# Four message-passing layers on one core: the last node stage moved into the last edge layer's turns, node tiles taken in the order of their size

## The edit

- The node tiles get a rank by their number of groups, the smallest first, and their groups are laid out in that order; `rank_d` holds the tile at each rank. Rank k has all its groups in by the end of group 9(k+1) at the latest.
- In layer 3 the node stage of the tile at rank k stands in turn k + 3: both transposes, both products, and both normalisations (the second half of them a turn later). Rank 15's sum comes after the last turn. The multiplication by gamma goes from GpSimd to VectorE.
- VectorE makes layer 3's one-hots four at a time. All gather indices of layer 3 are made at once (`idx3`), and GpSimd's gathers are written out without a loop.
- The counting in `seen` goes from layer 3 to the batch-norm stage of layer 1 (288 steps on VectorE), and the degree products with it.
- Output rows are stored by a loop that reads the tile's number from a register.

```diff
 def bins(turn, k, loc, bin_of, bin_at_rank):
-    step(v.tensor_tensor_scan(gend[:, :], grp[:, :], grp[:, :], 0.0, ALU.add, ALU.bypass))
+    step(v.scalar_tensor_tensor(size_key, grp[:, :], float(NT), iota_b, ALU.mult, ALU.add))
+    step(v.tensor_tensor(rank_le, expand(size_key, 1, NT), expand(size_key, 2, NT), ALU.is_le))
+    step(v.tensor_tensor(rank_tmp, rank_le, expand(grp[:, :], 1, NT), ALU.mult))
+    step(v.tensor_reduce(gend[:, :], rank_tmp, AX.X, ALU.add))
...
+    step(v.tensor_reduce(rank_of, rank_le, AX.X, ALU.add))
+    step(v.tensor_tensor(rank_le, expand(rank_of, 1, NT), expand(iota[:, 1:NT + 1], 2, NT), ALU.is_equal))
...
-    step(v.tensor_tensor(gcmp[turn], expand(gend[:, :], 1, groups), expand(iota[:, 0:groups], 2, NT), ALU.is_le))
+    step(v.tensor_tensor(gcmp[turn], expand(rank_end, 1, groups), expand(iota[:, 0:groups], 2, NT), ALU.is_le))
+    step(v.tensor_tensor(gcmp[turn], gcmp[turn], expand(next_bin, 1, groups), ALU.mult))
...
 # GpSimd, layer 3
-gather(3, table[2], "L2_st", 16 * NT, "seg")
-for n in range(NT):
-    pool.wait_ge(sem("L3_t"), n + 1)
-    pool.tensor_tensor(t[:, :], t[:, :], gamma3, ALU.mult).then_inc(sem("L3_g"), 1)
+for T in range(ST):
+    wait(pool, sem("L3_seg"), T - H8 + 1)
+    pool.indirect_dma_start(gath[T % H8][:, :], None, table[2],
+                            bass.IndirectOffsetOnAxis(ap=idx3[:, T:T + 1], axis=0)).then_inc(sem(f"gath{T % H8}"), 16)
 # VectorE, layer 1's batch-norm stage
+def see(T, bin_of, half):
+    wait(dve, sem("L1_seen"), T - 1)
+    at = seen[:, bass.ds(bin_of, 1), P * half:P * half + P].rearrange("p o d -> p (o d)")
+    v.scalar_tensor_tensor(at, iota[:, 0:P], small[:, bass.ds(T, 1), C_LOC], at.bitcast(F32), ALU.is_equal, ALU.add)\
+        .then_inc(sem("L1_seen"), 1)
...
+    regs = bin_registers(bin_d, c, nf * per // 8, first // 8)
     for f in range(nf):
+        for r in range(per):
+            t = f * per + r
+            see(first + c * (nf * per) + t, regs[t // 2], t % 2)
         dve.wait_ge(sem(evs), c * nf + f + 1)
         v.bn_stats(...)
 # TensorE, layer 3
+def node3(i, j):
+    if isinstance(i, int) and i < 3:
+        return
+    k = i - 3
+    if j == 0:
+        own_turn3(k)                  # four transposes of the tile's own rows
+    if j == 2:
+        sum_turn3(k, 4)               # four transposes of its sums
+    if 4 <= j < 8:
+        neighbours3(k, j - 4)         # product with w_neigh, a quarter
+    if 8 <= j < 12:
+        self3(k, j - 8, 0, 7)         # product with w_self, a quarter
...
 # ScalarE, layer 3
+def edges3(i):
+    k = i - 3
+    sum_copy3(k, ranked(mybir.EngineType.Activation, rank_d, k))   # waits for L3_acc >= 9 * (k + 1)
+    own_turned3(k, 0)
+    turned3(k, 4)
+    root3(k - 1, 1)
+    output3(k - 1)
+    own_copy3(k + 1, ranked(mybir.EngineType.Activation, rank_d, k + 1))
...
+    root3(k, 0)
 # VectorE, layer 3
+def edges3(i):
+    regs = bin_registers(bin_d, i)
+    k = i - 3
+    n = ranked(mybir.EngineType.DVE, rank_d, k)
+    for j in range(U):
+        if j % 4 == 0:
+            onehots3(i, j + 4)        # one tensor_tensor of 4 x 128, is_equal
+        if j == 2:
+            residual3(k - 1)
+        if j == 4:
+            v.tensor_tensor(x3, x_flat[:, bass.ds(n * D, D)], beta3, ALU.add)
+        if j == 6:
+            shift3(k - 1)
+        if j == 12:
+            sum3(k, n, 7)
+        if j % 2:
+            ...                       # adds the bank to acc, as before
-ends = seen[:, bass.ds(regs[j // 2], 1), :]
-v.tensor_tensor(ends, ends.bitcast(F32), oh[:, k - 1:k + 1, :].rearrange("p a n -> p (a n)"), ALU.add)
```

More of the change, by code:

```diff
@@ L81, in expand, with part3 @@
     return ap.unsqueeze(axis).broadcast_to(shape[:axis] + [n] + shape[axis:])
-def half3(n, first):
-    return max(1, 2 * n) if first else min(2 * n + 3, 2 * NT)
+FIRST3 = 5
+def part3(k, second):
+    return NORMS[3] + 2 * k + 1 + second
 class Chain:
@@ L128, in build @@
         small = sb("small", [P, ST, SMALL])
+        s1c = ExitStack()
+        seen = sb("seen", [P, NT, 2 * P], F32R, s1c)
+        s1c.close()
         gath = [sb(f"gath{k}", [P, D]) for k in range(H8)]
@@ L201, in build @@
         y_in = dense0[:, 4:6, :].rearrange("p a (t c) -> p (a t) c", c=NY)
+        rank_le = acc[:, 10496:10752].rearrange("p (a b) -> p a b", b=NT)
+        rank_tmp = acc[:, 10752:11008].rearrange("p (a b) -> p a b", b=NT)
+        size_key, rank_of, ordered, rank_end, next_bin = (acc[:, 11008 + NT * k:11008 + NT * (k + 1)] for k in range(5))
         gcmp = [acc[:, 8192:8192 + NG * NT].rearrange("p (g b) -> p g b", b=NT),
@@ L244, in build @@
         s2d = ExitStack()
-        dn = [sb(f"dn{k}", [P, 8, P], F32, s2d) for k in range(2)]
         dnT = [sb(f"dnT{k}", [P, 8, P], F32, s2d) for k in range(2)]
+        own_row = sb("own_row", [P, D], F32, s2d)
+        sum_row = sb("sum_row", [P, D], F32, s2d)
         dz = [wbuf[:, at:at + D] for at in (5632, 6144, 7168, 7680)]
[L248 to L258, removed]
+        st3 = sb("st3", [P, 2, 6], F32, s2d)
+        mv3 = sb("mv3", [P, 2, 2], F32, s2d)
+        std3 = sb("std3", [P, 2], F32, s2d)
+        sc3 = sb("sc3", [P, 2], F32, s2d)
+        sh3 = sb("sh3", [P, 1], F32, s2d)
+        oh3 = sb("oh3", [P, H8, P], F32, s2d)
+        idx3 = sb("idx3", [P, ST], I32, s2d)
         s2d.close()
@@ L288, in build @@
         bias3, gamma3, beta3 = wbuf[:, 5120:5632], wbuf[:, 4096:4608], wbuf[:, 6656:7168]
-        own = acc[:, NT * D:2 * NT * D].rearrange("p (n d) -> p n d", d=D)
+        z3, x3, y3 = (acc[:, NT * D + D * k:NT * D + D * k + D] for k in range(3))
+        x_flat = x_res[:, :, :].rearrange("p n d -> p (n d)")
         acc2 = acc[:, :].rearrange("p (n d) -> p n d", d=2 * D)
@@ L437, in _ @@
                 sp.dma_start(table[2][n * P:n * P + P, :], x_res[:, n, :]).then_inc(sem("L2_st"), 16)
-            sp.wait_ge(sem("L3_seg"), 4 * U)
+            sp.wait_ge(sem("L3_seg"), U)
             load(w_neigh, a["w3"].rearrange("(k p) n -> p k n", p=P)[:, 4:8, :], "s_dense")
             load(gamma3, a["gamma"], "s_dense")
-            for n in range(NT):
[L443 to L446, removed]
+            with sp.Fori(0, NT) as k:
+                n = ranked(mybir.EngineType.SP, rank_d, k)
+                sp.wait_ge(sem("L3_y"), k + 1)
+                sp.dma_start(a["out"][bass.ds(n * P, P), :], y3).then_inc(sem("L3_st"), 16)
+            sp.wait_ge(sem("L3_st"), 16 * NT)
         @block.gpsimd
@@ L931, in _ @@
-            idx3(0, 0)
-            def edges3(i):
[L934 to L944, removed]
@@ L947, in _ @@
[L947 to L959, removed]
@@ L975, in _, with root3 @@
[L975 to L986, removed]
+            def root3(k, second):
+                act.wait_ge(sem("norm_mv"), part3(k, second))
+                nc.scalar.activation(std3[:, second:second + 1], mv3[:, second, 1:2], ACT.Sqrt, bias=eps_ln[:, :])\
+                    .then_inc(sem("norm_std"), 1)
@@ new lines, in own_copy3, with sum_copy3, own_turned3 @@
+            def own_copy3(k, n):
+                wait(act, sem("L3_xtr"), k)
+                nc.scalar.activation(own_row[:, :], x_flat[:, bass.ds(n * D, D)], ACT.Copy).then_inc(sem("L3_xs"), 1)
+            def sum_copy3(k, n):
+                act.wait_ge(sem("L3_acc"), NG // NT * (k + 1))
+                wait(act, sem("L3_ntr"), k)
+                nc.scalar.activation(sum_row[:, :], acc[:, bass.ds(n * D, D)], ACT.Copy).then_inc(sem("L3_as"), 1)
+            def own_turned3(k, half):
+                act.wait_ge(sem("L3_xtr"), k + 1)
+                wait(act, sem("L3_own"), k - half)
+                nc.scalar.activation(dnT[0][:, 4 * half:4 * half + 4, :], bank[6][:, :], ACT.Copy).then_inc(sem("L3_xT"), 1)
@@ new lines, in turned3, with output3 @@
+            def turned3(k, b):
+                act.wait_ge(sem("L3_ntr"), k + 1)
+                wait(act, sem("L3_mm"), k)
+                nc.scalar.activation(dnT[1][:, 4:8, :], bank[b][:, :], ACT.Copy).then_inc(sem("L3_nT"), 1)
+            def output3(k):
+                act.wait_ge(sem("L3_sh"), k + 1)
+                wait(act, sem("L3_st"), k * 16)
+                nc.scalar.activation(y3, z3, ACT.Identity, bias=sh3[:, :], scale=sc3[:, 1:2]).then_inc(sem("L3_y"), 1)
+            def edges3(i):
+                k = i - 3
+                started, before = (not isinstance(i, int) or i >= 3 + e for e in range(2))
+                if started:
+                    sum_copy3(k, ranked(mybir.EngineType.Activation, rank_d, k))
+                if started:
+                    own_turned3(k, 0)
+                    turned3(k, 4)
+                if before:
+                    root3(k - 1, 1)
+                if before:
+                    output3(k - 1)
+                if not isinstance(i, int) or i >= 2:
+                    own_copy3(k + 1, ranked(mybir.EngineType.Activation, rank_d, k + 1))
+                if isinstance(i, int) and i == TURNS - 1:
```

(212 more changed lines are left out.)

173 lines of the change are left out of this document (31 added, 142 removed).

## The program it belongs to

```python
x = layernorm(x + L0(x, weight, src, dst, edge_weight))     # weighted rows of x @ W.T
x = layernorm(x + L1(x, edge_attr_64, ...))                 # relu(x[src] + e @ W_e), two matmuls, two batch norms
x = layernorm(x + L2(x, edge_attr_4, edge_attr_8, ...))     # tensor products with an edge MLP
x = layernorm(x + L3(x, src, dst, deg, W_self, W_neigh, bias, gamma, beta))

def L3(x, edge_src, edge_dst, deg, W_self, W_neigh, bias, gamma, beta):
    neigh_mean = segment_sum(x[edge_src], edge_dst, n) / max(deg, 1)[:, None]
    h = x @ W_self.T + neigh_mean @ W_neigh.T + bias
    return layernorm(h) * gamma + beta
```

## Baseline

| | us |
|---|---|
| median of 3 runs (2669.04 to 2676.12) | 2672.16 |
| the profiled execution's own time | 2676.38 |
| its span | 2674.6 |
| VectorE's one-hots for the places of layer 0, products L1044 | 122.3 to 344.4 |
| batch-norm matmuls of layer 1, L1173 and L1186 | 1219 to 1447 |
| edge products of layer 3, L1093: first start to end of the last | 2211.1 to 2587.8 |
| last addition of layer 3's edges, L1493, to the end | 2589.2 to 2674.6 |

### One profiled run, no edit

The page is one execution under the profiler, slowest core; times in us unless marked ns, Lnnn a source line. Parts: engine busy times, 40 slices in busy tenths (PEclk is TensorE's granted clock), DMA queues, the critical chain, the costliest instruction groups (busy, mean ns, idle before and its releaser), DMA issues.

```text
span 2674.6 us, 49233 instructions
## 1 busy us (share of the span) xinstructions
PE 2355.4 (88%) x9788; PEld 1460.4 (55%) x9788; DVE 2007.8 (75%) x5040; ACT 1265.8 (47%) x3363; POOL 1649.0 (62%) x1731
## 2 busy tenths in 40 slices
PE   2877719999939999999998799999999988999987
PEld 1566604444426666654444688888888883333333
DVE  7599927888779999981203599999999985566648
ACT  1488822333345555552233577777777750101005
POOL 4777777777757667750002377777777737777742
PEclk9999959999969999999999899999999999999999
DMA  7522248888857777780000554545544427777751
GB/s 277 156 66 60 60 120 278 293 288 285 290 166 223 219 218 219 218 175 0 0 0 10 171 148 146 151 139 146 148 145 146 147 92 200 218 207 207 206 113 64
DMA packets 222797, 428.82 MB, mean 160 GB/s; under 512 B 100624, under 2 KB 102288, under 8 KB 222608
## 3 DMA queue, kind: packets, MB, share of 16 engines
q0 software_dynamic: 99072, 308.37, 40.2%
q1 hardware_dynamic: 117200, 109.56, 13.0%
q10 hardware_dynamic: 6464, 10.20, 1.2%
HBM read 363.65 MB, written 62.13 MB: 159 GB/s over the span
## 4 chain that ended last, share of the span: by engine, by line
PE 61%; DVE 8%; DMA 6%; issue 5%; ACT 2%; POOL 2%; DVEq 1%; POOLq 0%; SPq 0%; ACTq 0%
PE bank L1087 8%; PE bank L1265 7%; PE bank L1093 7%; PE bank L1154 6%; PE bank L1267 5%; DMA gath<-nodes,idx 5%; PE bank L1186 4%; PE bank L1173 4%; PE bank L1128 3%; PE bank L1129 2%; PE bank L1064 2%; PE bank L1248 2%; PE bank L1249 2%; PE bank L1269 2%; PE bank L1308 1%
## 5 line engine op out<-in xcount | busy, mean ns | idle before, releaser
L487 POOL DMA_INDIRECT gath<-nodes,idx x576 | 560.0, 972 | 228.3 <-issue 118.0
L527 POOL DMA_INDIRECT gath<-nodes,idx x288 | 296.3, 1029 | 204.3 <-ACT idx L873 98.1
L889 ACT ACTIVATE scaled<-wbuf,slot 128x128 f32<-128x128 f32 x1152 | 364.2, 387 | 0.7 <-PE bank L1269 0.7
L474 POOL DMA_INDIRECT slots_by_dst<-stage_d,drow x256 | 277.6, 1084 | 115.5 <-issue 77.3
L1093 PE MATMUL bank<-gath,wbuf 128*128 128x512 f32 x576 | 296.6, 625 | 41.3 <-DMA gath<-nodes,idx 31.7
L1265 PEld LDWEIGHTS bank<-scaled,prod 128*128 128x128 f32 x2304 | 302.0, 191 | 24.8
L487 POOL DMA_INDIRECT gath<-projected,idx x272 | 261.9, 963 | 86.9 <-issue 57.6
L1265 PE MATMUL bank<-scaled,prod 128*128 128x128 f32 x2304 | 303.8, 275 | 0.0
L1087 PE MATMUL bank<-gath,small 128*128 128x512 f32 x544 | 262.2, 600 | 12.0 <-DVE small L1463 6.3
L1483 DVE TENSOR_TENSOR acc<-acc,bank 128x512 f32 x272 | 186.6, 686 | 100.4 <-PE bank L1087 86.1
L1267 PE MATMUL bank<-scaled,prod 128*128 128x384 f32 x576 | 234.2, 488 | 0.0
(11 more groups left out here) (239 smaller groups left out, 4763.6 us busy)
## 6 DMA issues: line engine op xcount, KB each, us to landing
acc<-slots_by_dst SPq DMA_DIRECT2D x70, 320.0 KB, 3.8
last_parts<-hidden SPq DMA_DIRECT2D x36, 512.0 KB, 3.7
gath<-nodes,idx POOLq DMA_INDIRECT x864, 3.7
slots_by_dst<-pad_d SPq DMA_DIRECT2D x1, 11520.0 KB, 35.4
hidden<-last_hi SPq DMA_DIRECT2D x72, 128.0 KB
hidden<-last_lo SPq DMA_DIRECT2D x72, 128.0 KB
stage_d<-in_edge_attr SPq DMA_DIRECT2D x32, 256.0 KB
nodes<-gath SPq DMA_DIRECT2D x32, 256.0 KB, 2.0
```

Source lines behind the costliest of these rows:

```text
L474: pool.indirect_dma_start(slots_d, bass.IndirectOffsetOnAxis(ap=drow[:, h, k:k + 1], axis=0), stage_d[:, h, k, :], None).then_inc(sem(f"s_ ...
L487: pool.indirect_dma_start(gath[k][:, :], None, source, bass.IndirectOffsetOnAxis(ap=idx[:, h, k:k + 1], axis=0))\
L527: pool.indirect_dma_start(gath[k][:, :], None, table[1], bass.IndirectOffsetOnAxis(ap=idx[:, h, k:k + 1], axis=0))\
L889: nc.scalar.activation(scaled[j % 4][:, m, :], oh2[:, k, :], ACT.Copy, scale=y[:, m:m + 1])\
```

## Measured

New time over old: 0.9844, so faster.

The changed kernel took 2630.91 us, the median of 4 runs (2629.89 to 2632.78), against 2673.32 us for the kernel before (4 runs). The ratio is 0.9844, with a 95% interval of 0.9826 to 0.9861, so it is 42.4 us faster.

| | before, us | after, us | difference |
|---|---|---|---|
| start to the first edge product of layer 3 | 2211.1 | 2216.7 | +5.6 |
| from there to the end of the last addition of layer 3's edges | 378.0 | 397.0 | +19.0 |
| from there to the end | 85.5 | 15.7 | -69.7 |

A forecast was written before the change was run, and what follows sets the result against it. The prediction took GpSimd's gathers and TensorE, at nearly the same rate, to pace the last edge layer, with nothing overlapping after it. Its terms, -66 + 29 + 1 + 3 = -33 us, gave 2640 us, between 2615 and 2674.

The forecast's parts named there:

- What is left after the last sum: End of the kernel after layer 3's last sum: one tile's chain, an estimated 19 us where 85 stood, 66 less.
- How long a turn gets: Layer 3's turns 3 to 17: TensorE has no room, 22.8 us a turn, so the layer takes 406 us, 29 longer.
- the 60 us of neighbour products: Node stage of layer 3: the neighbour half, 16 x 4 products, 60.1 us, goes inside turns 3 to 17.
- Room on VectorE: Layer 3: VectorE has room, losing 61 us of counting, getting one-hots by fours and taking about 7 us a turn.
- The counting moved to batch norm: Batch-norm stage: 288 counting steps of about 0.35 us each on VectorE just fit; 3 us added.
- The set-up: Set-up: ranking adds some 17 us to VectorE, but only about 1 us ahead of the row numbers counts.
- The way to the other side: Slower case: ring waits make turns 26 us, 0.6 us counting steps delay batch-norm 25 us; about 2710 us, chance 0.12.

## Afterwards

### Why the prediction came out right in size and direction, and where its terms were off

The prediction was 2640 us, a gain of 33 us, with 2615 to 2674 as its range. The kernel took 2630.91 us, a gain of 42.4 us (ratio 0.9844, interval 0.9826 to 0.9861). The main cause was forecast rightly: the 85.5 us in which the last node stage ran alone, after all edges, became 15.7 us, because only the last tile's chain is left there. In exchange the edge layer grew by 19.0 us and all that stands ahead of it by 5.6. No run kept the node stage behind the loop and took over the rest of the change; that the gain comes from the stage's place is read from these three parts of the span. The points in turn:

- **What is left after the last sum.** It was put at 19 us, 66 less than before. It is 15.7 us, 69.7 less. The copy, transposes and four products took 6.0 us (2613.75 to 2619.75), the two normalisations and the last output 7.1 us, and the store the rest.
- **How long a turn gets.** The claim was that TensorE has no room, and that a turn with a node tile becomes 22.8 us: 24 products of 0.86 us, eight transposes of 0.14 to 0.27 us, rounded up for hand-offs. TensorE does pace it, at 22.03 us. Of the terms in the sum this one was mis-sized most, and it makes most of the difference between 33 and 42 us: the layer grew by 19.0 us where 29 was forecast. In the timeline of a middle turn the 24 products take 20.6 us (0.858 each), the eight transposes push the next product back by 0.94 us in all, and 0.49 us goes by ahead of the second four, most of it the wait for ScalarE's copy; together 22.0 us. The forecast had in effect taken the transposes at their upper bound, 2.2 us; the hand-offs did cost something. That TensorE is the pace was shown from both sides: with four more products per tile a turn took 25.46 us, 3.43 us more, exactly their own time, and the kernel 2684.07 us; with six fewer it took 20.8 us, where the gathers limit it, and the kernel 2618.4 us.
- **Where the 60 us of neighbour products went.** Before, a middle turn took 20.3 us, the pace of the gathers, and TensorE's own work in it was 17.6 us (20 products and four transposes), so 2.7 us a turn lay free. (The profile's busy share, 38.5 of 40 us, hides this.) The four products and four transposes moved in are 3.9 us; with the wait of 0.49 us they used up the free time and lengthened a middle turn by 1.7 us, 26 us over 15 turns. The layer grew by 19.0 us only, because outside its middle turns the kernel before had lost more: its last two turns, counted from addition to addition, took 49.2 us, against 46.5 after, and in one early turn TensorE stood idle 4.57 us for a late gather. This line is of the kernel before:

```profile
2301.76 3.75 PE L1093 MATMUL bank<-gath,wbuf 128*128 128x512 f32 x4 [4.57 <-DMA gath<-nodes,idx]
```

- **Room on VectorE.** It was said to have room, having lost the counting and got its one-hots by fours. With the one-hots made one at a time and an addition as long as the counting put back, the kernel took 2638.47 us, 7.6 us more, and a turn 0.5 us more. It has room, but this is not quite free.
- **The counting moved to batch norm.** It was priced at 3 us; it cost nothing that shows. Its steps are 0.347 us each as estimated, VectorE rose to 36.27 of 50 us beside a full TensorE, and the stage ended as much later than before (5.4 us) as it had begun (5.1 us).
- **The set-up.** This step failed. The prediction said that of the ranking's steps only about 1 us, ahead of the row numbers, counts, because VectorE and TensorE stand idle from 350 to 400 us while GpSimd scatters. It looked for a wait on VectorE's results and there is none. (VectorE itself came out of these steps 11.6 us later, where 17 had been estimated.) But the scatters are themselves the path, and they were slowed: the last one started at 404.4 us instead of 398.6. They began 1.4 us later, and lost the rest beside the multiplications that the ranking adds on VectorE (2.56 and 4.69 us, two inputs each). Beside the second one a scatter took 4.42 us instead of 0.97 (the two lines below). With the ranking taken out the last scatter started at 397.7 us and the kernel took 2623.94 us. With four more such operations it took 2644.55 us and the scatters ended 12.5 us later, although nobody waited for the operations; with four reductions of the same length in their place 2632.04 us, and these delay VectorE's own results just as much. The Trainium skill, "GPSIMD Engine Reference", section "Specifications", says that GpSimd's SBUF interfaces are shared with VectorE, with contention when a VectorE instruction has two SBUF inputs. These runs agree, and show how much it is here: one scatter per 4.73 us instead of one per 1.27 us.

```profile
112.51 4.42 POOL L488 DMA_INDIRECT slots_by_dst<-stage_d,drow  x1 [0.30 <-issue]
```
```profile
111.40 4.69 DVE L1426 TENSOR_TENSOR acc<-acc 128x4352 f32<-128x4352 f32 x1
```

- **The way to the other side.** A slower kernel was expected if TensorE, ScalarE and VectorE waited for each other in a ring, with turns of 26 us, and if a counting step took 0.6 us. Neither came: turns of 22.03 us and steps of 0.347 us.

### What to carry to other kernels

A stage that stands alone behind a loop is worth moving into it even if the loop is nearly full: price it by the work of the engine that will be the pace, product by product, with the pitch read from a timeline of them back to back, and take the hand-offs as small if they are issued a few steps ahead (0.49 us a turn of 22.03 here). Once that engine is the pace, each further instruction can cost all of its time, as four more products did here. And an engine that is idle later is not free now: look for what its operations do to the engine beside it that is on the path, above all VectorE operations with two SBUF inputs beside GpSimd's indirect DMAs.

### What the runs showed of the hardware that was not expected

- An indirect DMA's instruction on GpSimd, 0.97 us alone, ends about 0.8 us after the VectorE operation with two SBUF inputs beside which it starts: 8.36 us beside the scan of 8.69 us (kernel before), 4.42 us beside a tensor_tensor of 4.69 us. Beside a one-input reduction of the same 4.69 us it keeps its 0.97 us.

```profile
49.22 8.36 POOL L474 DMA_INDIRECT slots_by_dst<-stage_d,drow  x1 [0.30 <-issue]
```
```profile
48.12 8.69 DVE L1361 TENSOR_TENSOR_SCAN acc<-acc 128x4096 f32<-128x4096 f32 x1
```

- The same holds in layer 3, with short operations. In the kernel with fewer node products, 36 of the 231 gathers from 2280 to 2580 us take more than 1.03 us, up to 1.46. Each of the 36 starts 0.06 to 0.46 us after a VectorE operation with two SBUF inputs (most are the one-hots by fours) and ends 0.81 to 0.83 us after that operation; most of the others take 0.94 or 0.95 us. This lifts the floor of a turn there from 16 x 1.25 = 20.0 us to 20.8.

```profile
2384.09 1.35 POOL L562 DMA_INDIRECT gath<-nodes,idx  x1 [0.30 <-issue]
```
```profile
2383.94 0.69 DVE L1785 TENSOR_TENSOR oh<-iota,small 128x512 f32<-128x512 f32 x1 [1.92 <-issue]
```

- The gathers of the last two turns land late, in the kernel before and the changed one (9.1 us after their issue, near the end of the layer) and in the one with fewer node products. With these edges 134 of the 144 groups hold edges; the last 20 tiles are padding, whose indices are all 0. In the kernel with fewer node products, 2565 to 2592 us, the DMA share is 1.0 at 143 to 160 GB/s, where the layer's middle had 0.74 at 214, and a gather landed 11.0 us after its issue instead of about 4. That all 128 rows of such a gather are the same row of HBM may be the cause; no run tried other indices.

```profile
2570.00:2575.00 5.00, 4.07 (x15) 1.80 (x15) 1.81 (x3) 0.79 (x2) 3.95 (x4) 1.00 0.99 155
```
